# A decoder layer with a routed feed-forward: batched routing, statistics applied on ScalarE, and value products in alternating column halves

### What does this kernel compute?

```python
x = x + linear_attention(layernorm(x))      # 16 heads of 8, elu(q)+1, elu(k)+1, then a layernorm with gamma, beta
x = x + cross_attention(layernorm(x), ctx)  # 16 heads of 8, 77 context rows of width 96
x = x + routed_ffn(layernorm(x))            # 8 experts, top 2, width 512, capacity 2560 slots per expert and choice

# cross attention, per batch entry
attn = softmax(clip(q @ k.T * scale, -1e4, 1e4))   # [16, 128, 77]
y    = (attn @ v) @ Wo + bo                        # attn @ v: 77 rows contracted, 8 columns per head

# routing, for each choice k in 0, 1
pos  = cumsum(onehot(expert))[expert] - 1          # place of the token in its expert's list
slot = expert * C + pos if pos < C else dropped
```

### Which lines change?

In the value products, the four heads of a lower quadrant and the four of an upper one take turns, matmul by matmul; they begin when both quadrants' weights are copied, and the transposes of quadrants 2 and 3 stand together between the two pairs. The other changes: routing (choice of experts, counting, placing) is done in batches of four groups, and of one group at the end; its ranks go to the rotating banks instead of a corner of `S`, logits come out untransposed, and all four quadrants of a tile's scores are reduced and shifted by one VectorE instruction each. Normalisation of `hn` and `xn2` moves from VectorE to ScalarE, the third layernorm is written straight into the rows to be scattered. The pipeline is unrolled. `w2_s` shares its space with `pT` and is loaded after the last value products.

```diff
@@ by_values
-                for q in range(HG):
-                    pe.wait_ge(pt_freed, n * 4 + q + 1)
-                    at = slice(64 * (q % 2), 64 * (q % 2) + 64)
+                for pair in range(2):
+                    pe.wait_ge(pt_freed, n * 4 + 2 * pair + 2)
                     for j in range(HG):
-                        h = q * HG + j
-                        ins = pe.matmul(pv[at, (q // 2) * P:(q // 2 + 1) * P], v2[:, b, h, :],
-                                        pT[:, b % 2, h * P:(h + 1) * P], start=(j == 0), stop=(j == HG - 1))
-                    if q < 2:
-                        transposes(g, b, q + 2)
+                        for half in range(2):
+                            h = (2 * pair + half) * HG + j
+                            ins = pe.matmul(pv[64 * half:64 * half + 64, pair * P:(pair + 1) * P], v2[:, b, h, :],
+                                            pT[:, b % 2, h * P:(h + 1) * P], start=(j == 0), stop=(j == HG - 1))
+                    if pair == 0:
+                        transposes(g, b, 2)
+                        transposes(g, b, 3)
@@ softmax_shift
-                for half in range(2):
-                    qs = slice(2 * half, 2 * half + 2)
-                    dve.wait_ge(scored, n * 2 + half + 1)
-                    dve.tensor_reduce(mraw[:, half, :].rearrange("p (q h) -> p q h", q=2),
-                                      S[:, qs, 0:HG * NK].rearrange("p q (h k) -> p q h k", k=NK),
-                                      AX.X, ALU.max).then_inc(m_raw, 1)
...
+                dve.wait_ge(scored, n * 2 + 2)
+                dve.tensor_reduce(mraw.rearrange("p (q h) -> p q h", q=HG),
+                                  S[:, :, 0:HG * NK].rearrange("p q (h k) -> p q h k", k=NK),
+                                  AX.X, ALU.max).then_inc(m_raw, 1)
...
-                for q in range(HG):
-                    c = q * HG * NK
-                    dve.scalar_tensor_tensor(
...
+                dve.scalar_tensor_tensor(
+                    out=z[:, b % 2, :].rearrange("p (q h k) -> p q h k", q=HG, k=NK),
+                    in0=S[:, :, 0:HG * NK].rearrange("p q (h k) -> p q h k", k=NK),
...
@@ scores
-                        pe.wait_ge(z_ready, n * 4 - 3 + q)
+                        pe.wait_ge(z_ready, n)
@@ body of TensorE
+                if C:
+                    k = ENDS[gc]
+                    w = 2 * E * tiles_of(k)[0]
+                    pe.wait_ge(chosen, (k + 1) * CHOOSE)
+                    dst, done = begin("ranks", i)
+                    pe.matmul(dst[:, 0:w], later[:], hot[:, 0:w], start=True, stop=True)
+                    pe.matmul(dst[:, w:2 * w], ones[:], hot[:, 0:w], start=True, stop=True).then_inc(done, 1)
...
-                    pe.matmul(dst[0:E, :], wr_s[:], xn3T[:], start=True, stop=True).then_inc(done, 1)
+                    each_tile("lg", i, part(xn3T), lambda b: wr_s[:], width=E)
...
-                    for b in range(T):
-                        ins = pe.transpose(logits[:, b * E:(b + 1) * E], lgT[:, b * P:(b + 1) * P], ident[0:E, 0:E])
-                    ins.then_inc(routed, 1)
...
-                    pe.matmul(ranks[:, 0:T * 2 * E], before[:], flat, start=True, stop=True)
-                    pe.matmul(ranks[:, T * 2 * E:], ones[:], flat, start=True, stop=True).then_inc(ranked, 1)
@@ body of ScalarE
-                    empty(xn2T[:], "xn2T", i)
+                    normal(lambda b: xn2[:, b, :], lambda b: x1[:, b, :], rs2, shift2, rs2_ready, xn2_ready, gm)
...
+                    normal(lambda b: hn[:, b, :], lambda b: hs[:, b, :], hrs, hshift, hrs_ready, hn_ready, i)
@@ constants, loop and loads
+BATCHES = [(0, 4), (4, 8), (8, 12), (12, 13), (13, 14), (14, 15), (15, 16)]
...
-            with eng.Fori(LAG["V"] + 1, NG - 1) as i:
-                body(i)
...
+            for i in range(LAST + 1):
+                body(i)
...
-            sp.dma_start(w2_s[:], w2).then_inc(ffn_in, 16)
...
+            b, n = use_of("pv3", NG - 1 + LAG["X"])
+            sp.wait_ge(filled[b], n + 1)
+            sp.dma_start(w2_s[:], w2).then_inc(ffn_in, 16)
```

More of the change, by code:

```diff
@@ L58 @@
 W_Q, W_K, W_V, W_D, W_Q2, W_O2 = range(6)
-USES = [("xnT", "L"), ("aoT", "R"), ("xn2T", "M"), ("q", "L"), ("x2", "R"), ("kp0", "L"), ("kp1", "L"),
[3 rows of a table removed]
-LAG = {"N": -1, "L": 0, "M": 1, "X": 2, "R": 3, "W": 4, "V": 5}
+USES = [("xnT", "L"), ("aoT", "R"), ("q", "L"), ("x2", "R"), ("kp0", "L"), ("kp1", "L"),
[3 rows of a table added]
+LAG = {"N": -1, "L": 0, "M": 1, "X": 2, "R": 3, "C": 4}
+LAST = 20
+BATCHES = [(0, 4), (4, 8), (8, 12), (12, 13), (13, 14), (14, 15), (15, 16)]
+ENDS = {e - 1: k for k, (s, e) in enumerate(BATCHES)}
+ROWS = 8
+SCATTER = {8: [0], 9: [1], 10: [2], 11: [3], 12: [4], 13: [5], 14: [6], 15: [7], 16: [8, 9], 17: [10, 12],
+           18: [11, 13], 19: [14], 20: [15]}
 def runs(stage, i):
-    return not isinstance(i, int) or 0 <= i - LAG[stage] < NG
+    g = i - LAG[stage]
+    return g in ENDS if stage == "C" else 0 <= g < NG
 def use_of(name, i):
@@ L77, in use_of @@
     mine = [s for n, s in USES[bank::2]]
[L78 to L81, removed]
+    before = sum(1 for j in range(i) for s in mine if runs(s, j))
     return bank, before + sum(1 for n, s in USES[bank:at:2] if runs(s, i))
@@ L106, in decoder_layer @@
         hmask16 = sb("hmask16", [P, NH])
-        expo = sb("expo", [P, T])
-        minus = sb("minus", [P, T])
+        expo = sb("expo", [P, 4 * T])
+        minus = sb("minus", [P, 4 * T])
         bq2s = sb("bq2s", [P, 1])
@@ L151, in decoder_layer @@
         rs2 = sb("rs2", [P, T])
+        shift2 = sb("shift2", [P, T])
         xn2 = sb("xn2", [P, T, P])
@@ L172, in decoder_layer @@
         rs3 = sb("rs3", [P, T])
-        xn3 = sb("xn3", [P, T, P])
-        row = sb("row", [P, T, ROW])
+        row = sb("row", [P, ROWS * T, ROW])
         xn3T = sb("xn3T", [P, T * P])
[L176 to L194, removed]
+        lg = sb("lg", [P, 4 * T, E])
+        low = sb("low", [P, 4 * T, E])
+        top = sb("top", [P, 2, 4 * T])
+        tie = sb("tie", [P, 4 * T, E])
+        tiem = sb("tiem", [P, 4 * T])
+        hot = sb("hot", [P, 2 * E * 4 * T])
+        gap = sb("gap", [P, 4 * T])
+        eg = sb("eg", [P, 4 * T])
+        eg1 = sb("eg1", [P, 4 * T])
+        begun = sb("begun", [P, 2 * E * 4 * T])
+        begun1 = sb("begun1", [P, 2 * E * T])
+        incl = sb("incl", [P, 2 * E * 4 * T])
+        pos = sb("pos", [P, 2 * E * 4 * T])
+        over = sb("over", [P, 2 * E * 4 * T])
+        carry = sb("carry", [P, 2 * E])
+        limit = sb("limit", [P, 2 * E])
+        slot_f = sb("slot_f", [P, 2, 4 * T])
+        slot = sb("slot", [P, 4, 2, 4 * T], U32)
         cnt = sb("cnt", [P, 2 * E])
@@ L252, in decoder_layer @@
         stats3, moments3, rs3_part, rs3_ready = sem("stats3"), sem("moments3"), sem("rs3_part"), sem("rs3_ready")
-        xn3_ready, chosen, placed, eg_ready, sent = (sem("xn3_ready"), sem("chosen"), sem("placed"),
-                                                     sem("eg_ready"), sem("sent"))
+        xn3_ready, chosen, placed, eg_ready = (sem("xn3_ready"), sem("chosen"), sem("placed"), sem("eg_ready"))
+        sent = [sem(f"sent{m}") for m in range(ROWS)]
         gate_steps = sem("gate_steps")
         counted = sem("counted")
-        kept, routed = sem("kept"), sem("routed")
-        ranked, ranks_read, row_filled = sem("ranked"), sem("ranks_read"), sem("row_filled")
         table_steps, tails_known, tails_in = sem("table_steps"), sem("tails_known"), sem("tails_in")
@@ L295, in iterations, with tiles_of @@
         def iterations(eng, body):
-            for i in range(LAG["V"] + 1):
+            for i in range(LAST + 1):
                 body(i)
-            with eng.Fori(LAG["V"] + 1, NG - 1) as i:
-                body(i)
-            for i in range(NG - 1, NG + LAG["V"]):
-                body(i)
+        def tiles_of(k):
+            first, end = BATCHES[k]
+            return (end - first) * T, first % ROWS * T
         def write_tails(eng, regions):
@@ L355, in ffn_load @@
             sp.wait_ge(tails_in, NREG * 16)
-            sp.wait_ge(sent, NG * T * 2 * 16)
+            for m in range(ROWS):
+                sp.wait_ge(sent[m], NG // ROWS * T * 2 * 16)
             sp.wait_ge(cleared, CLEARS * 16)
@@ L635, in body @@
             def body(i):
-                L, M, X, R = (runs(stage, i) for stage in "LMXR")
-                gm, gx, gr = (i - LAG[stage] for stage in "MXR")
+                L, M, X, R, C = (runs(stage, i) for stage in "LMXRC")
+                gm, gx, gr, gc = (i - LAG[stage] for stage in "MXRC")
                 if X:
@@ L643, in body @@
                 if X:
-                    if not (isinstance(gr, int) and gr < 1):
-                        pe.wait_ge(ranks_read, gr)
                     scores(gx, 0, range(2, 4))
                 if R:
+                    m, u = use_of("pvT3", i - 1)
+                    pe.wait_ge(freed[m], u + 1)
```

(181 more changed lines are left out.)

137 lines of the change are left out of this document (43 added, 94 removed), and 6 rows, old and new, of the table USES.

### What did one profiled run look like?

How to read it: one execution, slowest core, us unless ns; L and a number is a source line. 1 busy time by engine, 2 the same in 40 slices (tenths; PEclk the granted TensorE clock), 3 DMA queues, 4 the chain that set the end, 5 groups by cost and what they waited for, 6 DMA issues and landing times.

```text
span 1230.3 us, 26935 instructions
## 1 busy us (share of the span) xinstructions
PE 1041.4 (85%) x7507; PEld 836.8 (68%) x7507; DVE 800.5 (65%) x2440; ACT 601.3 (49%) x1093; POOL 546.4 (44%) x703
## 2 busy tenths in 40 slices
PE   3369999999999999999989998889129999999990
PEld 2247767677667666676766676666029999999990
DVE  1457777977888878788788887653225455555553
ACT  2124565454555655555555545534116666666650
POOL 4341342634635536446446454230445555545550
PEclk9999999998999999999999989967559999999995
DMA  8300000100100000000000000000032222233329
GB/s 331 148 13 1 13 14 1 31 14 18 31 0 30 23 7 30 17 13 30 4 26 30 0 22 14 9 18 5 20 81 68 66 65 67 66 102 101 98 79 273
DMA packets 70809, 60.92 MB, mean 50 GB/s; under 512 B 9051, under 2 KB 64065, under 8 KB 70496
## 3 DMA queue, kind: packets, MB, share of 16 engines
q1 hardware_dynamic: 52448, 38.49, 10.6%
q0 software_dynamic: 8704, 17.00, 4.3%
q10 hardware_dynamic: 9600, 4.73, 1.3%
HBM read 29.48 MB, written 31.75 MB: 50 GB/s over the span
## 4 chain that ended last, share of the span: by engine, by line
PE 60%; DVE 18%; issue 8%; ACT 6%; POOL 4%; DMA 3%; DVEq 1%; ACTq 0%; SPq 0%; POOLq 0%
PE bank L603 14%; PE S L397 11%; PE PT L408 10%; PE PT L586 9%; PE bank L623 6%; DVE z L1095 3%; PE S L573 3%; DVE mraw L1084 2%; PE bank L629 2%; DVE xn L1075 2%; ACT xn L836 2%; ACT z L842 2%; DVE mclip L1088 2%; PE bank L388 1%; POOL expert_rows L1004 1%
## 5 line engine op out<-in xcount | busy, mean ns | idle before, releaser
L603 PE MATMUL bank<-pT,v 77*64 77x128 f32 x2048 | 263.1, 284 | 0.9 <-DVE ao L1113 0.5
L603 PEld LDWEIGHTS bank<-pT,v 77*64 77x64 f32 x2048 | 215.8, 140 | 46.8 <-issue 33.5
L849 ACT COPY pT<-PT 77x512 f32<-77x512 f32 x256 | 143.4, 582 | 211.6 <-PE PT L586 210.3
L463 POOL DMA_INDIRECT y_rows<-x_hg,xt x144 | 143.8, 999 | 146.8 <-DVE x_hg L422 136.0
L586 PE MATMUL PT<-ident,z 128*77 128x128 f32 x1024 | 162.0, 293 | 23.3 <-ACT z L842 23.2
L1004 POOL DMA_INDIRECT expert_rows<-row,slot x128 | 129.7, 1014 | 117.1 <-DVE slot L1202 76.3
L586 PEld LDWEIGHTS PT<-ident,z 128*77 128x77 f32 x1024 | 118.3, 154 | 78.4 <-ACT z L842 46.4
L397 PE MATMUL S<-xtT,hs_hn 128*128 128x128 f32 x1152 | 157.8, 280 | 0.5 <-DVE xtT L431 0.3
L408 PE MATMUL PT<-xb_xbeta,z 128*128 128x128 f32 x1152 | 152.1, 275 | 0.0
L397 PEld LDWEIGHTS S<-xtT,hs_hn 128*128 128x128 f32 x1152 | 141.1, 193 | 5.6 <-issue 2.1
L408 PEld LDWEIGHTS PT<-xb_xbeta,z 128*128 128x128 f32 x1152 | 140.2, 192 | 0.0
(11 more groups left out here) (172 smaller groups left out, 1557.0 us busy)
## 6 DMA issues: line engine op xcount, KB each, us to landing
xt<-expert_rows SPq DMA_DIRECT2D x144, 65.5 KB, 1.8
y_rows<-zeros SPq DMA_DIRECT2D x16, 512.0 KB, 5.6
xs<-x SPq DMA_DIRECT2D x16, 256.0 KB, 2.8
w_s<-w SPq DMA_DIRECT2D x2, 2048.0 KB, 12.3
qT_cT<-y_rows SPq DMA_DIRECT2D x16, 256.0 KB
w_s<-y_rows SPq DMA_DIRECT2D x16, 256.0 KB, 4.4
out<-w_s ACTq DMA_DIRECT2D x16, 256.0 KB, 4.9
y_rows<-x_hg,xt POOLq DMA_INDIRECT x144, 2.3
```

The costliest lines, as they stand in the source:

```text
L463: pool.indirect_dma_start(out=y_rows[kt], out_offset=bass.IndirectOffsetOnAxis(ap=xt[:, slot, P:P + 1].bitcast(U32), axis=0), in_=ys[:, sl ...
L603: ins = pe.matmul(pv[at, (q // 2) * P:(q // 2 + 1) * P], v2[:, b, h, :], pT[:, b % 2, h * P:(h + 1) * P], start=(j == 0), stop=(j == HG - 1))
L849: act.copy(pT[:, b % 2, c * 512:(c + 1) * 512], PT[c % 2][0:NK, :]).then_inc(pt_freed, 1)
```

### What were the times without the change?

| what | value |
|---|---|
| time, median of 3 runs | 1237.78 us (1230.82 to 1241.97) |
| the profiled execution's own time | 1232.06 us |
| its span | 1230.3 us |
| mean granted TensorE clock | 0.943 |
| busy TensorE, VectorE | 1041.4 us (85%), 800.5 us (65%) |
| busy ScalarE, GpSimd | 601.3 us (49%), 546.4 us (44%) |
| costliest group: value products on TensorE (L603) | 2048 records, 263.1 us busy |
| chain that ended last | TensorE 60%, VectorE 18%, issue 8%, ScalarE 6% |

### What was expected?

TensorE was taken to set the pace in the pipeline of the 16 groups. From 1238 us, 96 less for value products, 45 more for waits and 20 less for the rest gave 1167 us, range 1110 to 1222.

### What happened to the run time?

The edit cost 5.8% of the run time.

| | before | after |
|---|---|---|
| median | 1234.51 us (1230.82 to 1241.97, 4 runs) | 1311.03 us (1298.36 to 1319.34, 4 runs) |
| ratio to before, 95% interval | | 1.0578 (1.0468 to 1.0687) |
| profiled execution: time, span | 1232.06, 1230.3 us | 1298.36, 1296.6 us |
| mean granted TensorE clock | 0.943 | 0.854 |
| value products, TensorE busy | 263.1 us | 152.6 us |

Medians are over all runs; ratios leave out runs more than 1.5% above the fastest of the same kernel.

What follows compares the result with a forecast made beforehand.

Steps and rivals of the forecast that it cites:

- That alternating the halves lets them run side by side: Value products: 16 alternating records take about 1.15 us, a tile 2.3 instead of 3.8, removing 96 us over 64 tiles.
- That TensorE would wait 0.7 us a tile for the second pair's copies: Between the value pairs: two ScalarE copies of 0.58 us against 0.6 us of transposes, adding 45 us in all.
- That the other changes would give back 20 us: Pipeline, where TensorE idles 60 us: lighter VectorE work and cheaper routing give back about 20 us.
- That time taken off TensorE where it is 92% busy comes off the total: Group pipeline, roughly 30 to 830 us: TensorE, busy 147.5 of 160 us, has its work and waits on the path.
- The slower side I named, 1260 us: Value products: halves hardly overlap at full clock, the 0.7 us wait remains, less 20 us elsewhere; chance of slower 0.07.

### Why was the prediction wrong?

I predicted 1167 us, 70 us below the kernel before; it took 1311 us. The main cause is one of the other changes, the move of the normalisation of `hn` (the normalised sum of the linear attention) from VectorE to ScalarE: with that move alone undone the kernel took 1245 us.

- **That alternating the halves lets them run side by side: right.** I put 16 alternating records at 1.15 us; they took 1.09 us, and the busy time of the value products fell from 263.1 to 152.6 us. The Trainium skill, "TensorE: Matmul & The Clock Gate", section "Part 3: Packing small matmuls — row/col tiling", says that small matmuls at different tile positions of the array, which for columns follow the partition where the output starts, run concurrently; this trace agrees, with 1.09 us for 16 records of two halves and 1.09 us for 8 of one.
- **That TensorE would wait 0.7 us a tile for the second pair's copies: right**, 0.72 us, and up to 1.2 us in tile 3, where two other pieces of ScalarE's work stand ahead of the copies.
- **That the other changes would give back 20 us: this step failed, and it is the main cause.** The term of -20 us measured +86: I argued from VectorE's busy time, which did fall by 129 us, and didn't follow what the moved work waits for in its new place. Without the alternation the other changes took 1318.7 us against 1232.9. The one responsible is the move of the normalisation of `hn` to ScalarE: there it starts 11.3 us after its moments begin, on VectorE it did after 5.0. GpSimd's two products on `hn` come later, its small steps for the next group's statistics stand behind those in its order, ScalarE's `xn` waits for them, `pvs` stands behind `xn`, and TensorE waited 3.5 us an iteration for `pvs` (a ScalarE copy of value products). With `hn` alone back on VectorE the kernel took 1245.4 us; with GpSimd's small steps alone moved ahead of the wait for `hn`, 1245.7 us. Either undoes 60 to 65 of the 77 us, so this chain was on the path.
- **That time taken off TensorE where it is 92% busy comes off the total: this step failed as well.** The sum had full speed on both sides. The 96 us of work less and 45 us of waits more that I put in should have given 51 us; with the alternation alone the kernel took 1253.8 us at the median, a ratio of 1.009 to the kernel before. TensorE's waits between 190 and 670 us were no longer than 1.7 us, but in the profiled execution 13 of the 51.2 us of an iteration ran at 1.2 GHz; before, most steady iterations had 2.4 GHz throughout, with TensorE busy 44.5 of 48.2 us. With 29 useless matmuls an iteration placed in the waits the clock stayed at 2.4 GHz, the iteration took 46.9 us and the kernel 1202.0 us, 0.973 of the kernel before. So the alternation with its waits filled gained 32 us, not 51, and without them filled nothing. Even those 32 us aren't all its own: at 2.4 GHz on both sides an iteration became 1.3 us shorter, about 20 us over 16, where the sum has 3.2 us (51 over 16); the kernel before, which loses some clock as well, wasn't run with useless matmuls. The same page of the Trainium skill, section "HAM oscillation — how this bites in real kernels", tells of a kernel whose waits for DMA between groups of matmuls bring the clock down again and again. This case's traces agree that the clock swings, with 0.94, 0.85 and 0.91 in three iterations in a row of the other changes alone; with the alternation alone it also fell where no wait was for DMA and none longer than 1.7 us.
- **The slower side I named, 1260 us, was for the wrong reason**: halves that don't overlap. They did overlap, and the time was 51 us above even that side.
- **How the two add up.** In the kernel after, useless matmuls in the waits raised the clock between 190 and 670 us from 0.85 to 0.96 and gave some 20 us; the chain of `hn` gave 60 to 65 us. The two aren't independent, since right behind the long wait for `pvs` the granted clock was 0.54. What the wait of some 2.5 us for `kvm` (a VectorE result ahead of the transposes of `xn2`) costs wasn't tried by itself; it may come from those transposes now standing behind the `kv` products. Nor was the alternation tried with quadrants 2 and 3 transposed ahead of the first pair, which might take the wait between the pairs away.

### What carries over to other kernels?

Work moved to a less busy engine lands at a place in that engine's order; ask when its input is ready, what stands ahead of it there, and who waits for its output, before counting the busy time it takes off. When TensorE sets the pace and its work is made shorter, expect some of the gain back as a lower clock unless the waits shrink with it; matmuls that nobody reads, put exactly into the waits, show in one run about how much of a loss is clock. Read a sum made at full clock as a lower bound on the time, not as the likeliest case.

### What did the runs show of the hardware?

- Two [77 x 64] float32 value products that write different halves of the output partitions ran side by side though both contract over the same 77 rows: 16 records in 1.09 us, about 55 ns apart ((1.09 - 0.27) / 15), against 117 ns for the 8 of one half in the same time ((1.09 - 0.27) / 7); 0.27 us is the usual length of one of these records.
- The clock fell without any long wait: with the alternation alone, waits of 0.3 to 1.5 us spread over the iteration and TensorE busy 42.8 of 51.2 us, it was 0.87; with useless matmuls in those waits, busy 43.7 of 46.9 us, it was 1.00.
- Adding TensorE work made a kernel faster twice: from 1.009 to 0.973 of the kernel before, and from 1.058 to 1.042.
